# Two attentions over eight batches: hardware loops over batches written out as straight code

### What is the reference?

```python
# layer 0: differential attention, 16 heads of width 8, softmax over 32 half heads of width 4
att = softmax(einsum('bhtd,bhnd->bhtn', q, k) * scale)
att = att.reshape(b, HEADS, 2, t, n)
att = att[:, :, 0] - lam * att[:, :, 1]
out = einsum('bhtn,bhnd->bhtd', att, v)
...
# layer 1: 16 heads of width 64, scores clipped
attn = einsum('bhnd,bhsd->bhns', q, k) * scale
attn = softmax(clip(attn, -11.0, 11.0))
out = einsum('bhns,bhsd->bhnd', attn, v)
return out.transpose(0, 2, 1, 3).reshape(b, n, INNER) @ Wo + bo
...
x = x + tanh(g_xattn[0]) * attention0(ctx, layernorm(x))
x = x + tanh(g_ffn[0]) * experts0(layernorm(x))
x = x + tanh(g_xattn[1]) * attention1(layernorm(x), ctx)
x = x + tanh(g_ffn[1]) * experts1(layernorm(x))
```

### Which lines change?

The two helpers that ran a batch step straight, in a loop and straight again now call it for all eight batches with plain numbers, on TensorE, ScalarE, VectorE and GpSimd; the loop of SyncE over the token loads is written out too. What had come from the loop register is now a constant. The instructions that compute, their order on each engine and the conditions they wait for stay the same.

```diff
--- before.py
+++ after.py
@@ -114,49 +114,30 @@
 
 
     def __init__(self, eng, sem):
-        self.eng, self.sem, self.n, self.base = eng, sem, 0, 0
+        self.eng, self.sem, self.n = eng, sem, 0
 
     def mark(self, ins):
         ins.then_inc(self.sem, 1)
         self.n += 1
 
     def follow(self):
-        self.eng.wait_ge(self.sem, self.base + self.n)
+        self.eng.wait_ge(self.sem, self.n)
 
     def link(self, ins):
         self.mark(ins)
         self.follow()
 
 
-def batches(eng, step, chain=None, links=0):
-
-
-    step(0, 0, 0, True, False)
-    turns = (BATCH - 2) // SLOTS
-    with eng.Fori(0, turns) as i:
-        if chain:
-            start, chain.base = chain.n, i * (SLOTS * links)
-        for j in range(1, SLOTS + 1):
-            step(i * SLOTS + j, j % SLOTS, i + j // SLOTS, False, False)
-    if chain:
-        assert chain.n - start == SLOTS * links
-        chain.n, chain.base = start + turns * SLOTS * links, 0
-    step(BATCH - 1, (BATCH - 1) % SLOTS, (BATCH - 1) // SLOTS, False, True)
-
-
-def batch_pairs(eng, step, chain=None, links=0):
-
-    step(0, 0, True, False)
-    turns = (BATCH - 2) // 2
-    with eng.Fori(0, turns) as i:
-        if chain:
-            start, chain.base = chain.n, i * (2 * links)
-        for j in (1, 2):
-            step(i * 2 + j, j % 2, False, False)
-    if chain:
-        assert chain.n - start == 2 * links
-        chain.n, chain.base = start + turns * 2 * links, 0
-    step(BATCH - 1, (BATCH - 1) % 2, False, True)
+def batches(step):
+
+    for b in range(BATCH):
+        step(b, b % SLOTS, b // SLOTS, b == 0, b == BATCH - 1)
+
+
+def batch_pairs(step):
+
+    for b in range(BATCH):
+        step(b, b % 2, b == 0, b == BATCH - 1)
 
 
 def build(nc, I, out):
@@ -581,10 +562,9 @@
             sp.wait_ge(xT_out, 2 * CHUNKS)
 
             load_tokens(1, 1)
-            with sp.Fori(0, (BATCH - 2) // 2) as i:
-                for j in range(2):
-                    sp.wait_ge(tok_split, i * 2 + (j + 1))
-                    load_tokens(i * 2 + (j + 2), j)
+            for b in range(2, BATCH):
+                sp.wait_ge(tok_split, b - 1)
+                load_tokens(b, b % 2)
             for c in range(CHUNKS):
                 sp.wait_ge(lin_used, c + 1)
                 sp.dma_start(tok(out)[:, TPK * c:TPK * c + TPK, :], x[:, TPK * c:TPK * c + TPK, :]).then_inc(out_stored, 16)
@@ -646,7 +626,7 @@
                     last_add = nc.gpsimd.tensor_tensor(xb[:, q], xb[:, q], od[:, q], ALU.add)
                 last_add.then_inc(x_added, 1)
 
-            batches(pool, step, c, 1)
+            batches(step)
 
             pool.wait_ge(x1_ready, 1)
             pool.wait_ge(xn_ready, CHUNKS * 1)
@@ -671,7 +651,7 @@
                     pool.wait_ge(s_clip, b * PAIRS_B + (m + 1))
                     nc.gpsimd.tensor_tensor(pclo[m % RING_B][:], pclip[m % RING_B][:], clip_hi_of(m), ALU.subtract).then_inc(s_low, 1)
 
-            batch_pairs(pool, step)
+            batch_pairs(step)
 
             pool.wait_ge(ld_f1, 16 * (4 + TPK))
             c.link(nc.gpsimd.tensor_scalar(blin[:], blin[:], tg[:, 3:4], None, ALU.mult))
@@ -842,7 +822,7 @@
                     if k == MAX_AT[1] and not first:
                         turn_max(b, 1)
 
-            batches(pe, step)
+            batches(step)
             last_b = BATCH - 1
             for h in range(B_TILES - PV_LAG, B_TILES):
                 times_v(last_b, last_b % SLOTS, h, True)
@@ -1035,7 +1015,7 @@
                         earlier(apply_v, b, par, m, LAG_B, first)
                     earlier(turn_o, b, par, m, LAG_B + 1, first)
 
-            batch_pairs(pe, step)
+            batch_pairs(step)
             last_b, par = BATCH - 1, (BATCH - 1) % 2
             for m in range(LAG_B + 1):
                 if m < LAG_B:
@@ -1180,7 +1160,7 @@
             nc.scalar.activation(lam_e[:], lam_s[:], ACT.Exp).then_inc(lam_exp, 1)
             act.wait_ge(qk_split0, 2)
             act.wait_ge(qk_split, 2 * (len(PIECES) - 1))
-            batches(act, step)
+            batches(step)
             save_o(BATCH - 1, 3)
 
 
@@ -1275,7 +1255,7 @@
                     elif not first:
                         copy_oT(b - 1, 1 - par, PAIRS_B - LAG_B - 1 + m)
 
-            batch_pairs(act, step)
+            batch_pairs(step)
             for m in range(PAIRS_B - LAG_B - 1, PAIRS_B):
                 copy_oT(BATCH - 1, (BATCH - 1) % 2, m)
             load_table(ACT.Sqrt)
@@ -1439,7 +1419,7 @@
                         stats(x, range(TILES - 2 * TPB, TILES - TPB))
 
 
-            batches(dve, step, c, 2 * QUADS + 2)
+            batches(step)
             combine(BATCH - 1, 2)
             combine(BATCH - 1, 3)
             dve.wait_ge(x_added, BATCH)
@@ -1594,7 +1574,7 @@
                         dve.wait_ge(out_used, BATCH - 1)
                         stats(x, range(TILES - TPB)[m - LAG_B - 2::PAIRS_B - LAG_B - 2])
 
-            batch_pairs(dve, step, c, PAIRS_B + 1)
+            batch_pairs(step)
             norm_o(BATCH - 1, PAIRS_B - 2)
             norm_o(BATCH - 1, PAIRS_B - 1)
             add_output(BATCH - 1)
```

### Where does the old version spend its time?

How to read it: one execution, slowest core, us unless ns; L and a number is a source line. 1 busy time by engine, 2 the same in 40 slices (tenths; PEclk the granted TensorE clock), 3 DMA queues, 4 the chain that set the end, 5 groups by cost and what they waited for, 6 DMA issues and landing times.

```text
span 655.5 us, 17128 instructions
## 1 busy us (share of the span) xinstructions
PE 568.6 (87%) x6594; PEld 381.2 (58%) x6594; DVE 451.7 (69%) x1054; ACT 345.6 (53%) x511; POOL 205.4 (31%) x169
## 2 busy tenths in 40 slices
PE   4776999998999999536986899997999799999684
PEld 3442334333344433436984688886888688888581
DVE  6676899997799994478755765664566456666554
ACT  2334677776677779310333665654565446565340
POOL 4195010100101001444000454544354435454241
PEclk9777999999899999555997999998999889999967
DMA  7232232353132000710000000000000000000002
GB/s 192 72 86 64 75 83 66 92 185 78 55 73 63 3 2 4 226 31 0 1 2 32 19 2 19 2 19 4 18 2 18 4 1 3 2 2 2 1 1 64
DMA packets 39813, 27.32 MB, mean 42 GB/s; under 512 B 6088, under 2 KB 36664, under 8 KB 39608
## 3 DMA queue, kind: packets, MB, share of 16 engines
q1 hardware_dynamic: 37824, 25.31, 13.6%
q10 hardware_dynamic: 1912, 0.89, 0.5%
HBM read 15.20 MB, written 7.34 MB: 34 GB/s over the span
## 4 chain that ended last, share of the span: by engine, by line
PE 72%; DVE 15%; issue 6%; ACT 4%; POOL 1%; ACTq 1%; DMA 0%; DVEq 0%; POOLq 0%
PE ps L736 10%; PE ps L945 8%; PE ps L786 8%; PE ps L965 7%; PE ps L766 5%; PE ps L1005 4%; PE ps L951 4%; DVE nmax L1367 3%; PE ps L983 3%; PE ps L984 2%; DVE onehot L1488 2%; PE ps L996 2%; PE ps L985 2%; PE ps L986 2%; PE ps L924 2%
## 5 line engine op out<-in xcount | busy, mean ns | idle before, releaser
L1367 DVE TENSOR_REDUCE nmax<-ps 128x2 f32<-128x512 f32 x256 | 166.1, 688 | 26.1 <-PE ps L736 21.0
L672 POOL TENSOR_TENSOR pclo<-pclip 128x1024 f16<-128x1024 f32 x64 | 123.8, 1935 | 139.9 <-DVE pclip L1583 139.9
L1161 ACT ACTIVATE pexp<-ps 128x1024 f32<-128x1024 f32 x128 | 130.0, 1027 | 52.1 <-PE ps L766 49.9
L736 PE MATMUL ps<-kaug,qaug 128*128 128x256 bf16 x512 | 93.3, 288 | 13.6 <-DVE nmax L1367 7.7
L1583 DVE TENSOR_SCALAR pclip<-pclip 128x1024 f32<-128x1024 f32 x64 | 47.0, 734 | 62.4 <-ACT pclip L1266 62.3
L786 PE MATMUL ps<-pexp,vbuf 128*9 128x256 f32 x1024 | 80.3, 387 | 0.8 <-ACT mT L1105 0.5
L1266 ACT ACTIVATE pclip<-ps 128x1024 f32<-128x1024 f32 x64 | 65.7, 1026 | 26.0 <-PE ps L965 23.0
L983 PE MATMUL ps<-v,pclip 128*128 128x65 f16 x512 | 69.2, 196 | 2.7 <-DVE on L1555 2.0
L736 PEld LDWEIGHTS ps<-kaug,qaug 128*128 128x128 bf16 x512 | 37.2, 100 | 58.0 <-DVE nmax L1367 36.0
L984 PE MATMUL ps<-v,pclip 128*128 128x64 f16 x512 | 68.8, 196 | 0.0
L986 PE MATMUL ps<-v,pclo 128*128 128x65 f16 x512 | 68.5, 195 | 0.0
(11 more groups left out here) (235 smaller groups left out, 1061.0 us busy)
## 6 DMA issues: line engine op xcount, KB each, us to landing
qk_dram<-parts SPq DMA_DIRECT2D x90, 64.0 KB, 2.1
qaug<-qk_dram SPq DMA_DIRECT2D x32, 96.0 KB
kaug<-qk_dram SPq DMA_DIRECT2D x30, 96.0 KB
w<-in_L_ffn_w SPq DMA_DIRECT2D x1, 2048.0 KB, 8.5
vbuf<-vp SPq DMA_DIRECT2D x8, 144.0 KB, 2.4
wkv<-in_L_xattn_Wkv SPq DMA_DIRECT2D x1, 1024.0 KB, 5.7
out<-x SPq DMA_DIRECT2D x4, 256.0 KB, 2.3
cx<-in_ctx SPq DMA_DIRECT2D x1, 896.0 KB, 7.7
```

The lines of the kernel that those rows point to most:

```text
L672: nc.gpsimd.tensor_tensor(pclo[m % RING_B][:], pclip[m % RING_B][:], clip_hi_of(m), ALU.subtract).then_inc(s_low, 1)
L736: mm = nc.tensor.matmul(ps[:, BANK_A[a % 2], SEQ * t:SEQ * t + SEQ], qaug[s][:, g, P * t:P * t + P], kaug[s][:, g, r, :], start=True, stop ...
L1161: nc.scalar.activation(pexp[k % PRING][:], ps[:, bank:bank + 2, :].rearrange("p r (n t) -> p r n t", n=TPB), ACT.Exp, scale=SCALE_A).then_ ...
L1367: nc.vector.tensor_reduce(nmax[g // HALF][:, :, r, g % HALF], ps[:, BANK_A[a % 2], :].rearrange("p (t n) -> p t n", t=TPB), AX.X, ALU.max, ...
```

### What were the times without the change?

| | before |
|---|---|
| median of 3 runs | 657.54 us (655.39 to 657.56) |
| profiled execution: its time, its span | 657.31 us, 655.5 us |
| TensorE matmul busy | 568.6 us (87%), 6594 matmuls |
| VectorE busy | 451.7 us (69%) |
| ScalarE busy | 345.6 us (53%) |
| GpSimd busy | 205.4 us (31%) |
| mean granted TensorE clock | 0.913 |
| chain that ended last | PE 72%, DVE 15%, issue 6%, ACT 4% |

### What did the forecast say?

Both attentions were taken as bound by TensorE, with three loop jumps on the path that sets the end: 9.9 us of holes plus 9.0 us of slow clock, so 657.5 - 18.9 = 638.6 us, between 634 and 646 us in 8 of 10 cases.

### What happened to the run time?

Run time went down by 2.9%.

| | before | after |
|---|---|---|
| median | 657.55 us (655.39 to 657.76, 4 runs) | 638.96 us (633.40 to 641.31, 4 runs) |
| ratio | | 0.9712, 95% interval 0.964 to 0.9784 |
| profiled execution: its time, its span | 657.31 us, 655.5 us | 641.31 us, 639.3 us |
| mean granted TensorE clock, profiled execution | 0.913 | 0.917 |

The kernel is 18.6 us faster by the medians. The four runs after lie further apart than those before; the fastest, 633.40 us, has a mean granted clock of 0.937, the slowest one of 0.917.

The account below looks back on a forecast made before the run.

Parts of the forecast that it names:

- the price of three jumps back to a loop's head: One jump in the first attention, two in the second; removing them and adding no arithmetic saves 18.9 us.
- the price by comparing equal work: Stretch with a jump less the same matmuls without: 5.72 us in the first attention, 6.36 and 6.84 in the second.
- The holes alone: Standstills of 3.36, 3.45 and 3.12 us on the chain before the next batch's first scores, 9.9 us in sum.
- the stretch of 8.08 us without a jump: First attention, read as holding a border between straight batch and loop body; TensorE busy 8.01 us, at full clock.
- a second part is the clock: Behind the holes TensorE runs a while at 1.2 GHz instead of 2.4, costing 9.0 us of the 18.9.
- every engine has to get the instructions of the loop's head again: At the three jumps all engines stand still; each hole, 3.12 to 3.45 us, is read as the cost of jumping.
- waits against constants count as nothing: Constants instead of register sums in waits gain nothing, since TensorE is full in loop bodies too.
- the bad case: Seven more straight batches' code arrives late, each paying 6.3 us, 44 us in all, about 683 us; slower given 0.03.

### Why was the prediction right, and the steps that were wrong?

The prediction said 638.6 us, as 657.5 us less the price of three jumps back to a loop's head, 18.9 us. Measured were 638.96 us, 18.6 us less than before. That the two agree to 0.4 us is in part luck: the four runs after lie between 633.40 and 641.31 us, and the interval of the ratio, 0.964 to 0.9784, allows any gain from 14 to 24 us.

**The main cause: three long jumps of TensorE.** At each of its three jumps back (one in the first attention, two in the second) TensorE stood still for 3.36, 3.71 and 3.38 us, and ran at half clock for some us behind it (granted clock 0.75 to 0.82 over the stretches around the jumps). Straight code has neither: the stretches around the three borders fell from 13.80, 18.83 and 19.31 us to 8.00, 12.42 and 12.40 us, 19.1 us in sum. A kernel in which TensorE alone kept its loops and all other engines were straight took 655.98 us, as much as the kernel before (ratio 0.9986, interval 0.9961 to 1.0012). One in which TensorE alone was straight and all others looped took 639.76 us, as little as the changed kernel.

**Right: the price by comparing equal work.** The prediction took each price as a stretch with a jump less a stretch with the same number of matmuls (88, 212) without one, at limits given by the same instructions of another engine: 5.72, 6.36 and 6.84 us, against 5.80, 6.41 and 6.91 us measured. The holes alone, 9.9 us, would have been half the answer. One reading was off without harm: the stretch of 8.08 us without a jump was said to hold the border from a straight batch into the loop, but it holds the one between batches 1 and 2, inside the loop's body. The border out of straight batch 0 in the first attention lies about 25 us earlier and has no hole either (83.37 to 91.45 us, again 8.08 us).

**Right in kind, off in size: a second part is the clock.** The prediction split the 18.9 us into 9.9 us of holes, as the chain shows them, and 9.0 us of slow clock behind them. TensorE's own idle time gives 11.1 us of standstill, with 0.68 us behind the third jump that the prediction did not count, and its busy time gives 8.0 us for the slow clock. The sum was not touched, since it came from whole stretches. Pauses made with a small transfer, in code without any jump, showed that a standstill is enough to bring the slow clock: behind 2.97 and 5.09 us without work the granted clock went to 0.50, behind 2.59 and 2.61 us it stayed at 1.00 and the pause cost only its own length. It stayed at 1.00 also behind one long jump, with TensorE alone looping, at which TensorE stood still for 2.92 us. The slow clock cost 1.6 to 1.7 us behind the pauses and 2.4 to 2.9 us behind the jumps; that difference is not explained.

**Wrong: "every engine has to get the instructions of the loop's head again".** The prediction said that all engines stand still in the hole, and read that as all of them paying for their own jump. In the hole at 450 us VectorE still worked for 0.8 us, ScalarE for 0.4 us and GpSimd for 1.6 us; then they were only waiting for TensorE. With ScalarE, VectorE, GpSimd and SyncE looping and TensorE straight, ScalarE crossed a jump with the same idle time of 0.46 us as one step later, and no stretch was more than about 0.2 us longer. What differs on TensorE is how much code lies in a turn: one batch of the second attention alone is more than 400 matmuls on TensorE, and 8 large exponentials with some 20 copies on ScalarE. A short jump on TensorE itself, over one wait, cost 0.06 to 0.22 us. That the other engines cross their jumps freely for this reason is argued from these two facts; no long body was tried on another engine. The number was not touched by this error, since all three holes were TensorE's; for another kernel it would be, because it predicts a gain from writing out a loop on any engine.

**Why a long jump costs: shown in part.** In the hole of the kernel before at 450 us exactly one packet starts, one of instructions, at its beginning, and packets of instructions come closer together behind the jump (5 in 21 us, 3 in the same stretch of straight code). Over the whole kernel there are 61 of them whenever TensorE loops and 52 whenever it is straight, whatever the other engines do, so a long jump goes with three more. On TensorE a long jump costs and a short one does not. The register work at the loop's head is not the cause, since entering the first turn in the second attention, which does it too, took 12.47 us against 12.42 us in straight code. By the Trainium skill, page "Runtime: NRT & Kernel Launch", section "Instruction fetch mechanics", a taken branch whose target is not among the pages at hand forces a fetch of the target before execution goes on; the trace agrees, with one packet of 16 KB in each of the three holes. Estimated from its share of the DMA time (2.8% of 16 engines over 4 us), the packet at 450 us took 1.8 us; why the engine resumes only about 1.6 us after its end is not shown by any run here.

**Right: waits against constants count as nothing.** From the last exponential of batch 1 to that of batch 2 in the second attention the kernel took 29.92 us inside the loop body and 29.86 us as straight code.

**Right: the bad case did not come.** The strongest way to a slower kernel was that the code of seven more straight batches would not arrive ahead of TensorE, which would have made 683 us. No border of the changed kernel has a hole, in the first attention with its heavy loads no more than in the second.

**Not foreseen: a part is given back elsewhere.** The profiled executions differ by 16.2 us and not by 19.1. Stretches whose code did not change took longer in this execution: behind the last exponential the same matmuls ran at a mean clock of 0.76 instead of 0.81 and the stretch took 49.90 instead of 47.93 us, and between the attentions it was 0.75 us more. Whether that is chance or follows from the change is not shown; it differs from run to run. The four runs after spread from 633.40 us (mean clock 0.937) to 641.31 us (0.917), and one trace alone would have given a gain of 16 us where the medians give 18.6.

### What carries over to other kernels?

A back jump over a long loop body, on TensorE in this kernel, can cost it 2.9 to 3.7 us of standstill and, where that lowers the clock, 2.4 to 2.9 us more: look in the chain of waits for pieces of "issue" of that size that recur once a turn, and price them by comparing stretches of equal work with and without a jump. Write out the loop on that engine and leave the others alone; TensorE straight with four looping engines was as fast as all straight. Where a standstill is shorter (2.6 us here) the clock may hold, and then it costs only itself. How long an engine stood still is read from its own idle time: the chain of waits showed 3.12 us where TensorE stood for 3.38 us.

### What did the runs show of the hardware that was not expected?

- A long jump does not always bring the slow clock: with TensorE alone looping, one at which TensorE stood still for 2.92 us (2.66 us on the chain) left the clock at 1.00 and cost 4.07 us in all, while the other two, of 3.41 and 3.64 us, cost 18.31 - 12.41 = 5.90 us and 14.53 - 8.00 = 6.53 us.
- In code without a jump a standstill of 2.97 us already brought the clock down to 0.50, and two of 2.59 and 2.61 us did not.
- A short loop of two turns costs TensorE 0.06 to 0.22 us; a jump back over the code of two or three batches costs it 2.9 to 3.7 us of standstill without the clock, and in two of the six such jumps it stood still again for 0.68 and 0.95 us, about 2 us after the first matmuls behind it.
- Each long jump of TensorE goes with three more instruction packets of 16 KB: 61 in both kernels with TensorE looping, 52 in all five without.
